# A hybrid vision block on one core: q and k projected once, 128 wide, scores as three 32-row products for two heads at a time, GpSimd's convolution taps in two runs ahead of its gathers

## The chip, the cores and the metric

The kernel runs on one core of a Trainium2 chip. All data is float32. The metric is the device time of one execution in microseconds (us). Three runs of the kernel before gave 1838.46, 1841.10 and 1843.31 us; the median is 1841.1 us. The profile comes from one further execution.

The engines are TensorE (PE; its weight loads are shown apart as PEld), VectorE (DVE), ScalarE (ACT), GpSimd (POOL) and SyncE (SP, which issues most DMAs). Each works through its own instructions in order, and semaphores join them.

## The reference, cut to what matters

```
x = x + window_attention(x) + dwconv5x5(v)        # per image of 8; 128 channels, 32 x 32
    # 256 windows of 2x2 pixels; each window attends to 4 chosen windows (16 keys), 8 heads
h = relu(dwconv3x3(fc1(x)));  x = x + fc2(h)      # 512 hidden channels
t = tokens(x)                                      # 1024 tokens, 128 wide
n = layernorm(t);  q, k, v = n@Wq+bq, n@Wk+bk, n@Wv+bv          # 4 heads of 32
s = softmax((q k^T) / sqrt(32) * mask) ; t = t + (s v) @ Wo + bo # mask: a band, (S-|i-j|)/S
n = layernorm(t);  t = t + mixture_of_8_experts(n)  # top 2, gelu
```

The 5x5 depthwise convolution of v is called LEPE in the kernel. The scores need more accuracy than one f32r product of q and k gives, so each of q and k is split into a high part (rounded to f32r) and a low part (the rest), and three products are added: high·high, high·low and low·high.

## The kernel before

**The loop.** The image is the unit of work. After a prologue for images 0 and 1, `stages_b_to_d(n, second, first)` runs for n = 0 to 7 (a loop for n = 0 to 5, then twice unrolled). It does, for image n, the 3x3 convolution (dw), fc2, a layernorm, the attention over 1024 tokens, the router and the experts; for image `second` = n+1 the second half of the window attention and LEPE; for image `first` = n+2 the first half of the window attention (projections, choice of windows). Each engine has its own code for these and its order is the order of that code. On PE it is the list `ORDER_B` made by `main_order()`, with LEPE groups put in ahead of the entries that `LEPE_BEFORE` names.

**The attention over tokens.** 32 units u: 8 tiles of 128 queries by 4 heads. For each unit PE makes 128 x 1024 scores in a PSUM tile `psB` (entry "scores"), DVE multiplies by the mask into `P` and finds the row maximum (L1112, a custom instruction, then L1120), ACT takes the exponential (L798), PE transposes P in eight pieces (entry "turned", L590), ACT copies the result to `PT` (L806), and PE multiplies by the values (`times_values`, L639; sums by L645 once in four units). PE's order is: turned u, scores u+3, values of an earlier unit. `psB` has three tiles, used in turn in the order of `ORDER_B`, so an entry waits until the one three places earlier has been read.

**q and k before.** For each head, q and k are projected by a 128 x 96 weight that holds the 32 columns three times. ACT writes a rounded copy to 96 rows of `STACKED` (L833), and DVE replaces 32 of these rows by the low part (L1159), so that one 96-row f32r product per half of the keys gives the sum of the three terms. That is eight entries (q, k by 4 heads) of two products each, with the scores of units 0 to 2 and "turned" 0 put in between.

**LEPE.** 25 taps plus the image itself (a "raster" product with the identity). For image 0 PE does all; later, PE does 15 taps and the raster as groups of 32 x 32 tiles (L500), and POOL the last 10 taps (`last_taps`, L1311 and L1314: multiply, then add into `XLEPE`) after its other work. `POOL_TAPS` is 10. PE's result goes through `LEPE_OUT`, then 16 DMAs (`spread_lepe`) into `XLEPE`, in which POOL's taps and the window attention's result are added too.

**POOL's order** for one image (`window_stage`): eight gathers of keys and values from a DRAM table (L1283; they wait for the table's store by SP), 16 products of keys (L1296, each summed by DVE at L988), value products and their sums (L1323, L1331), then the taps. DVE does all of these L988 sums (except some of image 0) ahead of its fc2 residual (L1140).

## Time and profile before

| what | us |
|---|---|
| median of the three runs | 1841.1 |
| the profiled execution | 1834.99 |
| its span | 1833.2 |
| one pass of the loop (n = 2: 601.0 to 809.2) | 208.2 |
| of it: attention over tokens (676.05 to 745.67) | 69.6 |

PE is busy 1594.0 us (87% of the span), DVE 1091.0, ACT 908.9, POOL 1148.6. A busy share is a mean over stages with different limits; which engine sets the end has to be read stage by stage, from what each engine waited for. In the rows below a line of the timeline gives the start from the beginning of the span, the time that the merged instructions took, the engine, the kernel line, operation, output<-inputs, shape, count, and in brackets the idle time ahead of it with what ended it ("issue": nothing that the profile shows). A plain float32 product of 512 columns stands as two records, an f32r product or a transpose as one.

### The profile page before, as it was taken

The numbers are of one execution on the slowest core, as the hardware profiler recorded it, in microseconds if no ns is written. First come the engines' busy times: TensorE is split into PE (matmuls) and PEld (weight loads), VectorE is DVE, ScalarE is ACT, GpSimd is POOL, SyncE is SP. The second block draws the span as 40 slices with busy tenths as digits, with TensorE's granted clock in tenths as the row PEclk, the third lists the DMA queues.
The fourth block names the chain that finished last, engine by engine and source line by source line (L and its number), as shares of the span: only waits on it lengthen the run. The fifth ranks groups of instructions, "written<-read, shape, count | busy, mean of one in ns | idle before, by whom it ended". The sixth has DMA issues, their size and how long they took to land.

```text
span 1833.2 us, 47362 instructions
## 1 busy us (share of the span) xinstructions
PE 1594.0 (87%) x19136; PEld 1025.1 (56%) x19136; DVE 1091.0 (60%) x2405; ACT 908.9 (50%) x1241; POOL 1148.6 (63%) x653
## 2 busy tenths in 40 slices
PE   2807889899999989899899989899898989898988
PEld 1503447565666557565566647565565647664665
DVE  3493677555755576555765667565765667432754
ACT  0001269433973269433873259523883349533962
POOL 2593999269972899269971899359981899400000
PEclk9658889999999999999999999999999989899998
DMA  3303000040003000040002100031002100000000
GB/s 124 128 12 119 22 13 2 1 152 14 2 2 126 27 13 2 1 140 25 1 2 98 56 13 2 1 129 33 6 2 71 70 12 2 1 13 1 1 1 12
DMA packets 32316, 66.49 MB, mean 36 GB/s; under 512 B 6241, under 2 KB 19553, under 8 KB 31969
## 3 DMA queue, kind: packets, MB, share of 16 engines
q0 software_dynamic: 9216, 33.56, 5.2%
q1 hardware_dynamic: 22880, 29.80, 5.1%
q8 instruction: 164, 2.69, 0.6%
q14 instruction: 56, 0.45, 0.1%
HBM read 46.56 MB, written 12.58 MB: 32 GB/s over the span
## 4 chain that ended last, share of the span: by engine, by line
PE 68%; DVE 10%; ACT 10%; issue 6%; POOL 5%; SPq 1%; DVEq 0%; DMA 0%; ACTq 0%; POOLq 0%
PE psB L433 17%; PE psB L590 10%; PE psB L561 8%; PE psA L500 6%; PE psA L639 6%; PE psB L608 6%; ACT P L798 3%; PE psB L570 3%; ACT PT L806 3%; DVE STACKED L1159 2%; PE psA L448 2%; POOL KV L1296 2%; DVE TN L1100 2%; PE psB L575 2%; DVE P L1112 1%
## 5 line engine op out<-in xcount | busy, mean ns | idle before, releaser
L1112 DVE CUSTOM_DVE_ANT_0 P<-psB,W 128x1024 f32<-128x1024 f32 x256 | 313.6, 1225 | 143.6 <-PE psB L433 116.7
L1296 POOL TENSOR_TENSOR KV<-KVSEL,Q 128x1024 f32<-128x1024 f32 x120 | 284.4, 2410 | 37.8 <-DVE S L988 22.9
L798 ACT ACTIVATE P<-P,NEGMAX 128x1024 f32<-128x1024 f32 x256 | 293.9, 1148 | 18.3 <-DVE NEGMAX L1120 17.0
L590 PE MATMUL psB<-W,P 128*128 128x128 f32 x2048 | 282.8, 281 | 15.8 <-ACT P L798 13.4
L1331 POOL TENSOR_TENSOR PROD<-PROD 128x1024 f32<-128x1024 f32 x180 | 276.3, 1535 | 14.1
L590 PEld LDWEIGHTS psB<-W,P 128*128 128x128 f32 x2048 | 227.0, 142 | 81.3 <-issue 41.6
L806 ACT ACTIVATE PT<-psB 128x1024 f32<-128x1024 f32 x256 | 261.8, 1023 | 12.1 <-PE psB L590 8.8
L433 PE MATMUL psB<-TN,W 128*128 128x512 f32 (+1 forms) x512 | 250.4, 623 | 12.3 <-DVEq L1162 9.2
L1283 POOL DMA_INDIRECT KVSEL<-window_table,CHOSEN x64 | 60.5, 945 | 309.7 <-DMA window_table<-KV 292.6
L433 PE MATMUL psB<-STACKED 96*128 96x512 f32 x512 | 190.2, 453 | 18.2 <-DVEq L1163 18.2
L1228 DVE SCALAR_TENSOR_TENSOR PT<-psB,PT 128x128 f32<-128x128 f32 x512 | 138.2, 343 | 112.3 <-PE psB L608 112.0
L1314 POOL TENSOR_TENSOR XLEPE<-XLEPE,KV 128x1024 f32<-128x1024 f32 x70 | 167.9, 2399 | 5.8
L561 PE MATMUL psB<-H_PAD,DIAG 32*32 32x512 f32 x4608 | 164.0, 617 | 3.4 <-ACTq L754 2.6
L639 PE MATMUL psA<-PT,V 128*32 128x128 f32 x4096 | 159.9, 278 | 3.3 <-issue 2.2
L853 ACT ACTIVATE P<-psB,W 128x1024 f32<-128x1024 f32 x64 | 71.3, 1114 | 168.6 <-PE psB L433 168.6
L433 PEld LDWEIGHTS psB<-TN,W 128*128 128x128 f32 (+1 forms) x512 | 87.9, 185 | 112.7 <-issue 79.6
L500 PE MATMUL psA<-V_PAD,W 32*32 32x256 f32 x3872 | 134.4, 400 | 14.7 <-issue 10.4
L639 PEld LDWEIGHTS psA<-PT,V 128*32 128x32 f32 x4096 | 97.9, 109 | 82.3 <-issue 82.3
L608 PEld LDWEIGHTS psB<-W,P 128*128 128x128 f32 x1024 | 125.3, 195 | 29.5 <-issue 29.5
L561 PEld LDWEIGHTS psB<-H_PAD,DIAG 32*32 32x32 f32 x4608 | 106.2, 105 | 52.2 <-issue 20.0
L767 ACT ACTIVATE PT<-psB,DW_COLS 128x512 f32<-128x512 f32 x64 | 40.5, 683 | 185.6 <-PE psB L561 183.7
L608 PE MATMUL psB<-W,P 128*128 128x128 f32 x1024 | 126.6, 279 | 3.8 <-ACT PT L859 2.4
(127 smaller groups left out, 2211.7 us busy)
## 6 DMA issues: line engine op xcount, KB each, us to landing
window_table<-KV SPq DMA_DIRECT2D x8, 1024.0 KB, 5.7
X<-x_by_window_dram SPq DMA_DIRECT2D x8, 512.0 KB, 5.0
XLEPE<-x_dram SPq DMA_DIRECT2D x8, 512.0 KB, 4.1
XLEPE<-P SPq DMA_DIRECT2D x128, 32.0 KB, 1.9
out_dram<-PT SPq DMA_DIRECT2D x8, 512.0 KB, 3.5
W<-packed_dram SPq DMA_DIRECT2D x1, 3714.5 KB, 11.5
KVSEL<-window_table,CHOSEN POOLq DMA_INDIRECT x64, 6.2
FC<-packed_dram SPq DMA_DIRECT2D x8, 64.0 KB, 2.1
```

The costliest lines, as they stand in the source:

```text
L433: mm = pe.matmul(ps[:, h * HALF:(h + 1) * HALF], lhs, rhs[:, h * HALF:(h + 1) * HALF], **kw)
L500: mm = pe.matmul(psA[b][32 * c:32 * c + 32, 256 * a:256 * a + 256], weights, values, start=tap == 0, stop=tap == TAPS5)
L561: mm = pe.matmul(banks[q][32 * j:32 * j + 32], DIAG[rows, TAPS3 * (2 * i + parity) + tap, :], H1_PAD[rows, parity, 16 * top + dy:16 * top ...
L590: mm = pe.transpose(ps[:, t * 128:(t + 1) * 128], P[:, i % P_BUFFERS, t * 128:(t + 1) * 128], ident)
L608: mm = pe.matmul(ps[:, t * 128:(t + 1) * 128], HG[:, i % 2, t * 128:(t + 1) * 128], w("w2", 128 * i, 128 * i + 128), **whole)
L639: pe.matmul(psA[s][rows, 0:128], V[:, t, rows], PT[:, (HEADS_C * c + h) % TURNED_BUFFERS, t, :], start=t == 0, stop=t == TT - 1)
L798: act.activation(P[:, b, :], P[:, b, :], ACT.Exp, bias=NEGMAX[:, b, 1:2], accum_out=L[:, q, h:h + 1]).then_inc(p_ready, 1)
L806: act.activation(PT[:, u % TURNED_BUFFERS].rearrange("k t q -> k (t q)"), psB[s][:], ACT.Copy).then_inc(b_free[s], 1)
L1112: dve.tensor_tensor_reduce(P[:, b, :], ps[:], w("band", at, at + TOK), 1.0, -3.0e38, ALU.mult, ALU.max, NEGMAX[:, b, 0:1]).then_inc(free, 1)
L1296: pool.tensor_tensor(PRODUCTS[i % 2].rearrange("p (k c) -> p k c", c=C), KVSEL[:, t, keys, 0:C], Q[:, t, q, :].unsqueeze(1).broadcast_to([ ...
L1314: pool.tensor_tensor(acc, acc, product, ALU.add).then_inc(lepe_done, 1)
L1331: pool.tensor_tensor(into, PROD[:, 0:keys * C], PROD[:, keys * C:2 * keys * C], ALU.add).then_inc(value_step, 1)
```

## The change

- **q and k.** `QK_W` holds Wq and Wk once, 128 x 128 each. Two new entries ("qk", half) project q and k for all heads, 512 tokens at a time. ACT writes `Q_HIGH` and `K_HIGH` (128 x 512 each), DVE writes `Q_LOW` and `K_LOW`. "qk" 0 waits for the first half of the layernorm alone. Scores 0 and 1 come ahead of the entry "v".
- **Scores.** An entry "scores" l is now half of the keys for two heads of a query tile: six f32r products, three terms by two heads, each with 32 rows. The two heads stand in different 32-row strips and write different PSUM banks. There are still 32 entries and their places in the attention are the same. DVE takes each entry in two pieces of 128 x 512 and joins the maxima of the two halves; `P` gets a fourth buffer.
- **LEPE.** POOL takes 14 taps. They are run ahead of the gathers of the same image (`first_taps`), into `POOL_LEPE` (half of `PROD`), which first gets the raster by DMA; after the eighth tap POOL waits until the router's weights of an earlier image are ready (`comb_ready`), except for image 1. PE adds `POOL_LEPE` as its raster product, which is now the first of each pass, and so waits for all taps of that image. PE's groups fall from 32 to 24 per image.
- **fc2** waits for its input in four pieces instead of for all of it, and no LEPE groups stand right ahead of it.
- **Values for LEPE** (`a_values`): PE's two products move from the experts to behind scores 4 and 5; their evacuation moves from ACT to DVE. For image 1 they move ahead of image 0's window exponentials.
- `LEPE_OUT` has its own memory; four small DMAs and six small copies are added to the set-up.

```diff
-    order += ["fc2", ("centred", 0, 0), ("centred", 0, 1), ("var", 0, 0), ("var", 0, 1), "v"]
-    for h in range(HEADS_C):
-        order.append(("q", h))
-        if h == 3:
-            order.append(("turned", 0))
-        order.append(("k", h))
-        if 0 < h:
-            order.append(("scores", h - 1))
+    order += ["fc2", ("centred", 0, 0), ("centred", 0, 1), ("var", 0, 0), ("var", 0, 1), ("qk", 0), ("qk", 1)]
+    order += [("scores", 0), ("scores", 1), "v", ("scores", 2)]
...
-POOL_TAPS = 10
+POOL_TAPS = 14
+TAPS_BESIDE_ATTENTION = 8
-LEPE_BEFORE = {("dw", 0, 0): 6, ("dw", 1, 0): 6, "fc2": 6, ("centred", 0, 0): 5, ("var", 0, 0): 3, "v": 6}
+LEPE_BEFORE = {("dw", 0, 0): 6, ("dw", 1, 0): 7, ("centred", 0, 0): 4, ("var", 0, 0): 2, ("qk", 0): 5}
+VALUES_BEHIND_SCORES = (4, 5)
...
                 elif kind == "fc2":
                     for k in range(4 * PAIRS):
+                        if k % 2 == 0:
+                            pe.wait_ge(h2_ready, 2 * PAIRS * n + k // 2 + 1)
...
-                    mm = two_halves(ps, QS[0:96, h, q * 128:(q + 1) * 128].bitcast(F32R),
-                                    KS[0:96, h].bitcast(F32R), **whole)
+                    pair, half = divmod(i, 2)
+                    q, first_head = pair // 2, 2 * (pair % 2)
+                    terms = ((Q_HIGH, K_HIGH), (Q_HIGH, K_LOW), (Q_LOW, K_HIGH))
+                    for k, (queries, keys) in enumerate(terms):
+                        for j in range(2):
+                            rows = slice(CH_C * (first_head + j), CH_C * (first_head + j + 1))
...
+                            a_values(first, VALUES_BEHIND_SCORES.index(name[1]))
...
+                    if k == TAPS_BESIDE_ATTENTION and not isinstance(m, int):
+                        pool.wait_ge(comb_ready, m - 1)
...
             def window_stage(m):
 
+                first_taps(m)
                 for t in range(WTILES):
                     gathers(m, t)
...
-                last_taps(m)
```

How the order of instructions moves at three places:

PE, in the attention, from one unit's values to the next (L590/L612 are the transposes, L639/L661 the values, L433 on STACKED and L607 the scores). Before:

```order
L433 MATMUL psB<-STACKED 128x512 x2
L639 MATMUL psA<-PT,V 32x128 x8
L536 REGISTER_ALU
L590 MATMUL psB<-W,P 128x128 x8
L546 REGISTER_ALU
L433 MATMUL psB<-STACKED 128x512 x2
L639 MATMUL psA<-PT,V 32x128 x8
```

After:

```order
L661 MATMUL psA<-PT,V 32x128 x8
L549 REGISTER_ALU
L559 REGISTER_ALU
L612 MATMUL psB<-W,P 128x128 x8
L607 MATMUL psB<-K_HIGH,Q_HIGH 128x512 x2
L607 MATMUL psB<-K_LOW,Q_HIGH 128x512 x2
L607 MATMUL psB<-K_HIGH,Q_LOW 128x512 x2
L661 MATMUL psA<-PT,V 32x128 x8
```

Between the transposes and the values stand three pairs of products with 32 rows where one pair with 96 rows stood.

PE, from the layernorm to the first scores (L582 are the values for the attention, TN the normalised tokens). Before:

```order
L582 MATMUL psB<-W,TN 128x128 x8
L546 REGISTER_ALU
L433 MATMUL psB<-TN,W 96x512 x6
L546 REGISTER_ALU
L433 MATMUL psB<-TN,W 96x512 x2
L534 ISA
L433 MATMUL psB<-STACKED 128x512 x2
L433 MATMUL psB<-TN,W 96x512 x2
```

After:

```order
L513 MATMUL psA<-V_PAD,W 32x256 x40
L593 MATMUL psB<-TN,QK_W 128x512 x2
L559 REGISTER_ALU
L593 MATMUL psB<-TN,QK_W 128x512 x2
L547 REGISTER_ALU
L607 MATMUL psB<-K_HIGH,Q_HIGH 128x512 x2
L607 MATMUL psB<-K_LOW,Q_HIGH 128x512 x2
L607 MATMUL psB<-K_HIGH,Q_LOW 128x512 x2
```

Four projection products stand where sixteen stood, scores follow at once, and the values come behind scores 1.

POOL, from the end of image 0's values (L1337/L1381) to the gathers for image 1 (the DMA row). Before:

```order
L1331 TENSOR_TENSOR Q<-PROD 128x128
L1337 TENSOR_TENSOR Q<-Q,SUMS 128x512
L1283 DMA KVSEL<-window_table,CHOSEN 128x1024 x8
L1296 TENSOR_TENSOR KV<-KVSEL,Q 128x1024 x16
L1323 TENSOR_TENSOR PROD<-KVSEL,S 128x2048
```

After (the two rows L1353 and L1356 stand there fourteen times in all; the first of them and, behind the last, the gathers are shown):

```order
L1381 TENSOR_TENSOR Q<-Q,SUMS 128x512
L1353 TENSOR_SCALAR KVSEL<-V_PAD,W 128x1024
L1356 TENSOR_TENSOR PROD<-PROD,KVSEL 128x1024
...
L1356 TENSOR_TENSOR PROD<-PROD,KVSEL 128x1024
L1321 DMA KVSEL<-window_table,CHOSEN 128x1024 x8
L1334 TENSOR_TENSOR KV<-KVSEL,Q 128x1024 x16
L1367 TENSOR_TENSOR PROD<-KVSEL,S 128x2048
```

The fourteen taps stand ahead of the gathers of the same image, where no tap stood.

## Rows read from the trace of the kernel before

**Rows 1.** Windows: us, PE, PEld, DVE, ACT, POOL busy (instructions), clock, DMA share, GB/s.

```profile
680.00:720.00 40.00, 39.54 (x500) 28.80 (x502) 29.33 (x73) 39.73 (x60) 37.63 (x25) 1.00 0.01 2
773.00:803.00 30.00, 30.00 (x154) 20.55 (x155) 16.78 (x59) 10.72 (x12) 11.37 (x10) 1.00 0.53 190
```

**Rows 2.** Timeline of PE's weight loads in the attention of n = 2.

```profile
682.33 0.86 PEld L590 LDWEIGHTS psB<-W,P 128*128 128x128 f32 x8 [0.83 <-ACT P L798]
...
712.02 0.86 PEld L590 LDWEIGHTS psB<-W,P 128*128 128x128 f32 x8 [0.20 <-issue]
712.85 0.30 PEld L433 LDWEIGHTS psB<-STACKED 96*128 96x128 f32 x2
713.52 0.38 PEld L639 LDWEIGHTS psA<-PT,V 128*32 128x32 f32 x16 [0.36 <-issue]
714.09 0.86 PEld L590 LDWEIGHTS psB<-W,P 128*128 128x128 f32 x8 [0.20 <-issue]
...
731.58 0.86 PEld L590 LDWEIGHTS psB<-W,P 128*128 128x128 f32 x8 [0.95 <-ACT P L798]
```

**Rows 3.** Timeline of PE: the first scores product alone, and the pair merged.

```profile
685.33 0.48 PE L433 MATMUL psB<-STACKED 96*128 96x512 f32 x1
...
685.33 0.71 PE L433 MATMUL psB<-STACKED 96*128 96x512 f32 x2
```

**Rows 4.** Timeline of weight loads where the shape of the tile changes.

```profile
738.08 0.86 PEld L590 LDWEIGHTS psB<-W,P 128*128 128x128 f32 x8 [0.20 <-issue]
739.11 0.38 PEld L639 LDWEIGHTS psA<-PT,V 128*32 128x32 f32 x16 [0.17 <-issue]
...
772.92 1.86 PEld L618 LDWEIGHTS psB<-W,PT 8*128 8x128 f32 x16 [0.55 <-issue]
```

**Rows 5.** Timeline of PE: fc1's products (128 rows) and fc2's (64 rows).

```profile
615.82 3.70 PE L433 MATMUL psB<-XR,W 128*128 128x512 f32 x8
...
634.74 7.14 PE L570 MATMUL psB<-PT,FC 64*128 64x512 f32 x32
```

**Rows 6.** Timeline behind the first layernorm, and the page's group of the score scaling.

```profile
652.66 2.05 PE L582 MATMUL psB<-W,TN 128*128 128x128 f32 x16 [0.36 <-DVEq L1101]
...
657.80 1.28 DVE L1159 SCALAR_TENSOR_TENSOR STACKED<-psB,W,STACKED 32x1024 fp32r<-32x1024 f32 x1 [0.43 <-ACT STACKED L833]
...
L1112 DVE CUSTOM_DVE_ANT_0 P<-psB,W 128x1024 f32<-128x1024 f32 x256 | 313.6, 1225 | 143.6 <-PE psB L433 116.7
```

**Rows 7.** Timeline: six LEPE groups on PE, and DVE's fc2 residual.

```profile
619.45 2.85 PE L500 MATMUL psA<-V_PAD,W 32*32 32x256 f32 x96
...
641.93 0.75 DVE L1140 SCALAR_TENSOR_TENSOR XR<-psB,W,XR 128x512 f32<-128x512 f32 x1 [5.74 <-PE psB L570]
```

**Rows 8.** Timeline of POOL and DVE around n = 0; two taps; a DMA group of the page.

```profile
141.28 1.06 POOL L1337 TENSOR_TENSOR Q<-Q,SUMS 128x512 f32<-128x512 f32 x1
171.46 0.97 POOL L1283 DMA_INDIRECT KVSEL<-window_table,CHOSEN  x1 [29.13 <-DMA window_table<-KV]
221.84 1.64 DVE L1140 SCALAR_TENSOR_TENSOR XR<-psB,W,XR 128x512 f32<-128x512 f32 x2
...
713.70 1.15 POOL L1311 TENSOR_SCALAR KV<-V_PAD,W 128x1024 f32<-128x1024 f32 x1 [0.20 <-POOL XLEPE L1314]
...
717.53 1.14 POOL L1311 TENSOR_SCALAR KV<-V_PAD,W 128x1024 f32<-128x1024 f32 x1 [0.21 <-POOL XLEPE L1314]
...
XLEPE<-x_dram SPq DMA_DIRECT2D x8, 512.0 KB, 4.1
```

**Rows 9.** Timeline of the prologue: SP's set-up DMA, POOL's first value product.

```profile
14.64 0.42 SPq L404 DMA_DIRECT2D PROD<-packed_dram  x1
...
92.55 4.26 POOL L1323 TENSOR_TENSOR PROD<-KVSEL,S 128x2048 f32<-128x2048 f32 x1 [9.23 <-ACT S L744]
```

**Rows 10.** Timeline: the router's last step on DVE, POOL's next gathers.

```profile
765.49 0.23 DVE L1220 TENSOR_TENSOR PT<-PT 128x64 f32<-128x64 f32 x1
...
789.16 0.99 POOL L1283 DMA_INDIRECT KVSEL<-window_table,CHOSEN  x1 [41.31 <-DMA window_table<-KV]
```

More of the change, by code:

```diff
@@ L370, in spread_lepe @@
                 sp.wait_ge(lepe_copied, 2 * (m + 1))
+                if not (isinstance(m, int) and m == 0):
+                    fence(sp)
+                    sp.wait_ge(x1_ready, m)
                 for a in range(LEPE_PASSES):
@@ L475, in lepe_taps @@
             def lepe_taps(m, groups):
+                image_0 = isinstance(m, int) and m == 0
+                last_tap = (LEPE_GROUPS if image_0 else SHARED_GROUPS)[-1][1]
+                raster = XLEPE if image_0 else POOL_LEPE
                 for a, tap in groups:
-                    if (a, tap) == LEPE_GROUPS[0]:
+                    if (a, tap) == (0, RASTER):
                         pe.wait_ge(diag_ready, 8)
@@ L512, in a_first_half @@
                         a_project(m, t, p)
-                for h in range(2):
-                    a_values(m, h)
             def emit(name, n):
@@ L682, in stages_b_to_d @@
                             a_logits(first)
-                        if name == ("hidden", 3):
-                            for h in range(2):
-                                a_values(first, h)
+                        if name[0] == "scores" and name[1] in VALUES_BEHIND_SCORES:
+                            a_values(first, VALUES_BEHIND_SCORES.index(name[1]))
                     if name == ("hidden", 1):
@@ L694, in _ @@
             a_first_half(0)
+            for h in range(2):
+                a_values(0, h)
             lepe_taps(0, LEPE_GROUPS)
+            for h in range(2):
+                a_values(1, h)
             for t in range(WTILES):
@@ L821, in stages_b_to_d @@
                     deviation(0, half, n)
+                for half in range(2):
+                    s = RING_B.slot(("qk", half))
+                    act.wait_ge(b_ready[s], RING_B.turn(("qk", half), n))
+                    for j, high in enumerate((Q_HIGH, K_HIGH)):
+                        act.activation(high[:, half * HALF:(half + 1) * HALF].bitcast(F32R), psB[s][:, j * HALF:(j + 1) * HALF],
+                                       ACT.Identity, bias=QK_COLS[:, j:j + 1]).then_inc(high_ready, 1)
                 if second is not None:
@@ L862, in stages_b_to_d @@
                     gelu(e)
-                    if first is not None and e == 3:
-                        a_values(first)
                     if second is not None and e - 2 in (NEXT_IMAGE, NEXT_IMAGE + 1):
@@ L1146, in stages_b_to_d @@
                     normalise(0, half)
-                run(steps, 1)
+                for half in range(2):
+                    ps, free = arrived(("qk", half))
+                    for j, (high, low) in enumerate(((Q_HIGH, Q_LOW), (K_HIGH, K_LOW))):
+                        dve.wait_ge(high_ready, 2 * (2 * n + half) + j + 1)
+                        link(dve.scalar_tensor_tensor(out=low[:, columns(half)].bitcast(F32R), in0=ps[:, columns(j)],
+                                                      scalar=QK_COLS[:, j:j + 1], in1=high[:, columns(half)],
+                                                      op0=ALU.add, op1=ALU.subtract))
+                    dve.sem_inc(free, 1)
+                    dve.sem_inc(qk_ready, 1)
+                for l in range(2):
+                    scale_scores(l)
                 ps, free = arrived("v")
@@ L1171, in stages_b_to_d @@
                         attended(u // HEADS_C - 2)
+                    if first is not None and u in VALUES_BEHIND_SCORES:
+                        values(first, VALUES_BEHIND_SCORES.index(u))
                     if u == PROJECTED + 3:
@@ L1320, in values @@
                 pool.wait_ge(e_ready, WTILES * m + t + 1)
+                if t == 0 and not (isinstance(m, int) and m == 0):
+                    pool.wait_ge(pool_lepe_read, m)
                 for q in range(PX):
```

187 lines of the change are left out of this document (100 added, 87 removed).

## The prediction

> **What bounds the kernel now.** I read the busy table by stage first, then the timeline of each stage, then the waits at its ends. In the attention PE is busy 39.54 of 40 us and ACT 39.73, and in the experts PE 30.00 of 30 [rows 1]. Two engines at full share call for the timeline. There PE's loads run from one unit's transposes to the next in 2.07 us (712.02 to 714.09), and each gap but one stands as "issue": PE waits for nobody [rows 2]. The step falls into 0.83 for the transposes (the scores' load follows at once), 0.67 for two scores products with a gap of 0.36 behind them, and 0.57 for the values with a gap of 0.20. ACT shows as the cause only now and then, as at 731.58, where 0.95 stands instead of 0.20 [rows 2]. So PE's own pace sets the attention, with ACT close behind: what PE gains there beyond a few per cent ACT would keep, but what PE loses is lost in full. In the experts a PE product saved is saved in full too. Two stages have other bounds: the stretch between the first layernorm and the steady attention is a chain through PE, ACT and DVE, and in n = 0 everything waits for POOL, since DVE's fc2 residual at 221.84 starts without an idle gap, behind the last of POOL's key products [rows 8].
>
> **The scores.** Two facts are needed: what an f32r pass of 512 columns takes, and what a change of tile shape costs. One product alone spans 0.48 us and two together 0.71, so the second ends 0.23 behind the first [rows 3]. That is the time of a pass. Two heads in different strips should share a pass: fc2's 32 records with 64 rows, in two strips, take 7.14, 0.223 each, while fc1's 128-row records of the same 512 columns take 3.70 for eight, 0.46 each [rows 5]. So an entry is three passes instead of two: +0.23. Behind the transposes the 96-row product's load starts 0.83 after the first of their loads [rows 2], but the load of the 128 x 32 tile, where no scores stand between, starts 1.03 after it [rows 4]: a change of shape costs 0.20. Products of 8 rows that follow products of 128 rows have a gap of 0.55 too [rows 4], so a change of the row count alone also costs. No row shows 128 x 128 followed by 32 x 128; the bounds are 0 and 0.20, and I take 0.20, as the 8-row case is nearest. The gaps behind the scores and the values stay. A step becomes 2.07 + 0.23 + 0.20 = 2.50. It counts for units 4 to 28, 25 steps: the earlier ones hide in the start-up chain, and the last three have no scores behind them. 25 x 0.43 = 10.75, less the 0.75 that the wait for ACT at 731.58 gives back when ACT has slack: +10.0 an image, **+80** for eight.
>
> The Trainium skill, page "TensorEngine Tiling (Array Packing)", section "Key Properties", says that changing the tiling mode, and not just the tile, drains the engine. The 0.55 and the 1.03 agree with it. By it the 0.20 stays in the sum; without it the sum would be 40 less.
>
> **q, k and the start of the attention.** Before, the values' products start at 652.66 [rows 6] and the transposes of unit 4, the first in steady pace, at 682.33 [rows 2]: 29.7 us, most of it eight rounds of ACT's copy and DVE's 1.28 us low part [rows 6]. After, four float32 products of 0.86 to 0.93 [rows 5] take 3.5. ACT and DVE work behind them in halves; a DVE piece of 512 columns costs 0.75 [rows 7], and the last low part comes 2.7 after the last product: 6.2. Scores 1 and its scaling take 3.2 more: 9.4. A scaling of 1024 columns costs 1.225 [rows 6], and 1.28 against 0.75 prices 512 columns at 0.53, so a piece costs 0.69 and an entry 1.5 to 1.9 with the maxima. Then DVE has the values' bias (1.25), a sum of the window attention (1.5) and scores 2 (1.5) to do before the tile that unit 1's transposes need is free: 13.7. Units 1 to 3 take 2.9, 2.9 and 1.9 (each of the first two with one `a_values` product of 0.9): unit 4 starts about 21.3 us behind the start, **-8.4** an image, -9.3 in n = 6 and 7, which have no `a_values`: **-69**. This is an estimate with many links; I give it 1.5 us an image either way.
>
> **dw to the layernorm, n = 1 to 6.** Six LEPE groups take 2.85 [rows 7], 0.475 each. Between the second dw and "var" 14 groups become 6 and one moves ahead of dw: 7 x 0.475 = 3.3, of which a part hid under ACT's evacuation. Between 2.3 and 3.3 I take -2.7; n = 7 has no LEPE and gains about 2 from fc2's earlier start. **-18.** The cover is DVE's idle time of 5.74 ahead of the fc2 residual [rows 7], which also pays for the next item; past it POOL's products would bind.
>
> **Experts.** Two products of 0.93 leave a stage that PE fills: -1.9 in n = 0 to 5, **-11**. Their price in the attention is counted above.
>
> **POOL.** In the loop the 14 taps cost nothing. Two taps start 3.83 apart [rows 8]. The second run of six takes 23.0 and can start at 765.7, when the router is done; the gathers behind it start at 789.16 in any case, as POOL has sat idle for 41.31 waiting for the table [rows 10]. So it ends at 788.7, with 0.4 us and the remaining 1.1 of DVE's idle time to spare. In n = 0 there is no such cover. POOL is free at 142.3, the raster lands 4.1 after its DMA is issued, and 14 taps of 3.83 are 53.6: the gathers, now queued behind the taps, start at about 200.4 instead of 171.46, **+29** [rows 8]. Behind them in POOL's queue are all 16 key products, DVE's sums wait for these, and its residual, which waited for nothing else at 221.84, moves by as much. PE waits for the taps as well, ahead of its first dw; its work up to fc2 is some 40 us and ends inside POOL's.
>
> **Prologue.** Four more DMA issues of 0.42 [rows 9] and six small copies: +2.5. Image 0's exponential now stands behind `a_values` of image 1 in ACT's queue, so behind two PE products and two evacuations. POOL waited 9.23 for that exponential [rows 9], so there is no cover: +3.5, between 1.9 (two products at the pace above) and 4.7 (at half that pace and an evacuation). **+6.**
>
> **Sum.** 80 - 69 - 18 - 11 + 29 + 6 = +17, of which I keep +16, as the last steps lose some of their overlap. The profiled execution took 1834.99, so 1851; it lies 6.1 under the median of the runs, so on their scale 1841.1 + 16 = **1857 us**, 0.9% slower. The gain in the start-up chain is real, and the longer step gives it back over 25 units.
>
> **Rivals.**
> 1. *No price for the change from 128 to 32 rows*: the scores' loads follow the transposes at once, as the 96-row loads do now. Each step is 0.20 shorter, 25 x 8 x 0.20 = 40: 1817, faster. For it: 96 rows cost nothing [rows 2]. Against it: the 0.55 of the 8-row products [rows 4]. 0.20.
> 2. *The scores arrive too late for ACT.* The first unit of a pair now needs both halves. From the transposes two units earlier it is 1.03 + 0.3 + 0.7 on PE, 1.2 on DVE, 1.4 on ACT: 4.6 of the 5.0 that two steps take. If hand-overs add a microsecond, each pair is 0.5 longer: 12.5 x 8 x 0.5 = 50, so 1907. 0.10.
> 3. *The two heads don't run side by side*: three more passes of 0.23 a step, 0.69 x 25 x 8 = 138: 1995. Against it stand fc2's pairs [rows 5]. 0.06.
> 4. *n = 0 hides its taps* because less waits for POOL there than I read: 1828. 0.04. The row at 221.84 speaks against it.
> 5. *The second run of taps holds up DVE*, whose copy of the window residual into the stream now falls under it; if that delays the table by a tap, 3.8, past the spare 1.5, five or six images lose 2.3: +14 on the forecast, 1871. The Trainium skill, page "SBUF — State Buffer", section "Who interferes with whom", says that a DVE copy between two SBUF tiles and a GpSimd operation can shut each other out for a whole instruction; no row here has that copy beside a tap. Inside the forecast's own range.
>
> **How the numbers follow.** The forecast has 0.60, with its own range 1843 to 1871 (the start-up term moves it by 12, the last rival by 14). About 0.3%, 5.5 us, can be told from no change. Faster than 1835.6: nearly all of rival 1, most of rival 4 and the forecast's edge, 0.24. Within: a sixth of the forecast and bits of the rivals, 0.12. Slower: 0.64. From 1812 to 1905 the range leaves out the lower third of rival 1, half of rival 2 and rival 3, 0.18.
>
> **What would show it.** In the profile after: L612's loads 2.50 apart with three pairs of L607 between, 0.23 from pair to pair (0.69 in all), and a gap of some 0.2 between transposes and scores; if that gap is missing, rival 1. If L612 waits for ACT in every second unit, rival 2. The loads of the two heads within 0.02 of each other, otherwise rival 3. POOL's first gathers for image 1 at about 206 (200.4 and the prologue), DVE's residual of n = 0 near 257. A pass of the loop should last about 205, so 3 less than 208.2. What would make the forecast wrong most easily is the start-up chain: unit 4 more than 3 us off.

## The result, and the profile after

The changed kernel takes **1880.0 us** (median of four runs, 1879.7 to 1881.1) against 1842.0 of the kernel before in the same comparison: 1.0185 times as long, 95% interval 1.0149 to 1.0221. It is slower, as forecast, but by 38 us where the forecast had 16. The profiled execution took 1879.7 us with this span:

```profile
span 1877.9 us, 47878 instructions
PE 1614.1 (86%) x19072; PEld 1034.6 (55%) x19072; DVE 1066.8 (57%) x2915; ACT 857.2 (46%) x1185; POOL 1247.2 (66%) x709
```

The attention is as the prediction drew it. Here is PE's timeline in n = 2 (start, length, engine, line, operation, tiles, shapes, count), to be set beside [rows 2, 3], with one row of its weight loads with the gap ahead of the scores:

```profile
740.41 1.09 PE L612 MATMUL psB<-W,P 128*128 128x128 f32 x8
741.44 0.51 PE L607 MATMUL psB<-K_HIGH,Q_HIGH 32*128 32x512 f32 x2
741.77 0.40 PE L607 MATMUL psB<-K_LOW,Q_HIGH 32*128 32x512 f32 x2
742.01 0.40 PE L607 MATMUL psB<-K_HIGH,Q_LOW 32*128 32x512 f32 x2
742.34 0.64 PE L661 MATMUL psA<-PT,V 128*32 128x128 f32 x16
742.91 1.09 PE L612 MATMUL psB<-W,P 128*128 128x128 f32 x8
743.93 0.19 PEld L607 LDWEIGHTS psB<-K_HIGH,Q_HIGH 32*128 32x128 f32 x2 [0.17 <-issue]
```

From transposes to transposes 2.50 us pass. Each row "x2" is two heads in one pass, the next pass follows 0.24 to 0.33 us behind, and between transposes and scores stands a gap of 0.17 that was not there. The start of n = 0 is as drawn too. PE waits for GpSimd's taps, the gathers come behind them, and DVE's residual behind those [rows 8]:

```profile
202.18 1.10 PE L513 MATMUL psA<-PROD,W 32*32 32x256 f32 x16 [32.68 <-POOL PROD L1356]
202.86 0.99 POOL L1321 DMA_INDIRECT KVSEL<-window_table,CHOSEN  x1 [0.83 <-POOL PROD L1356]
253.39 0.74 DVE L1174 SCALAR_TENSOR_TENSOR XR<-psB,W,XR 128x512 f32<-128x512 f32 x1
```

What the prediction had not looked at is the loop's end. Here is PE there, before (n = 1) and after (n = 2), each from the last expert on; in brackets is the idle time ahead:

```profile
596.79 2.51 PE L608 MATMUL psB<-W,P 128*128 128x128 f32 x21
601.02 2.41 PE L500 MATMUL psA<-V_PAD,W 32*32 32x256 f32 x78 [1.72 <-issue]
603.79 1.37 PE L500 MATMUL psA<-V_PAD,W 32*32 32x256 f32 x17 [0.35 <-issue]
```

```profile
845.73 2.06 PE L630 MATMUL psB<-W,P 128*128 128x128 f32 x17
851.54 1.10 PE L513 MATMUL psA<-PROD,W 32*32 32x256 f32 x16 [3.75 <-issue]
852.37 4.55 PE L513 MATMUL psA<-V_PAD,W 32*32 32x256 f32 x80
856.43 12.00 PE L574 MATMUL psB<-H_PAD,DIAG 32*32 32x512 f32 x288
```

The idle time is 3.75 us instead of 1.72, and the 80 LEPE products behind it (counted in records; a plain float32 product leaves two) take 4.55 us where 78 took 2.41. The windows around it (us, busy time of PE, PEld, DVE, ACT, POOL with instructions, granted clock, DMA share, GB/s) show why: PE gets 1.2 GHz (0.50) until 861, where before it got that from 604 to 607.4 only:

```profile
604.00:607.40 3.40, 3.40 (x68) 2.10 (x58) 2.00 (x3) 0.00 (x0) 2.66 (x2) 0.51 0.02 5
607.40:611.00 3.60, 3.60 (x126) 2.80 (x120) 2.23 (x2) 0.00 (x0) 3.60 (x2) 1.00 0.02 5
```

```profile
847.80:851.50 3.70, 0.00 (x0) 0.00 (x0) 3.48 (x11) 0.00 (x0) 3.53 (x2) 0.92 0.00 0
851.50:854.00 2.50, 2.46 (x48) 1.49 (x56) 2.28 (x5) 0.00 (x0) 1.36 (x2) 0.50 0.02 7
857.50:861.20 3.70, 3.70 (x81) 1.92 (x65) 1.67 (x2) 0.00 (x0) 3.70 (x3) 0.50 0.00 0
861.20:865.00 3.80, 3.80 (x135) 2.72 (x106) 1.99 (x2) 0.00 (x0) 3.80 (x2) 1.00 0.19 58
```

The idle time belongs to one instruction, the branch back to the loop's start. These rows list it for the kernel before (L701) and after (L726): count, shortest, median and longest in ns, first and last start. The shortest, 82 and 83, is the last one, which falls through:

```profile
L701 PEldq COMPARE_BRANCH  x6: 82/3368/3577, 389.2 to 1429.6; - x6
```

```profile
L726 PEldq COMPARE_BRANCH  x6: 83/5037/5299, 422.5 to 1480.6; - x6
```

A taken branch took 3.4 us before and takes 5.0 now, 2 of which the expert products still queued hide. While it waits, instructions come by DMA: the DMA view from the branch's issue to PE's next product (845.7 to 851.5) lists two queues (packets, MB, share of 16 engines), the gathers' last packets and the instructions:

```profile
q0 software_dynamic: 131, 0.45, 19.1%
q8 instruction: 2, 0.03, 4.1%
```

In the kernel before the same stretch (597.2 to 601.0) has one instruction packet and no gather. Counted from the load of unit 31's transposes, the gathers end at 61.3 to 62.0 us before and at 62.2 to 63.3 now. The branch is issued at 62.4 to 63.3 before and at 60.9 now, because the experts became 1.95 us shorter while the gathers ended about 1 us later. The Trainium skill, page "Runtime: NRT & Kernel Launch", section "Instruction fetch mechanics", says that code is fetched in blocks of 256 instructions and that a taken branch to code outside the fetched blocks must wait for a DMA. The 3.4 us and the q8 packet agree with it. That the gathers lengthen the wait had to be tried.

Where the 44.7 us between the two profiled executions (1835.0 and 1879.7) came from, by unit 0's transposes of each image:

| stretch | forecast | measured |
|---|---|---|
| start to unit 0 of n = 0 | +26.6 | +25.6 |
| five looped passes | -15 | +16.6 |
| pass n = 5, no branch | -3.9 | -6.4 |
| n = 6 to n = 7 | -1.3 | +3.0 |
| n = 7 to the end | +10 | +6.0 |

The pass that runs out of the loop shows what the change does when no branch comes between: in n = 5 the LEPE groups follow the experts at once and dw runs at 2.4 GHz.

```profile
1482.57 0.66 PE L513 MATMUL psA<-PROD,W 32*32 32x256 f32 x16
1483.03 2.39 PE L513 MATMUL psA<-V_PAD,W 32*32 32x256 f32 x80
1485.19 9.75 PE L574 MATMUL psB<-H_PAD,DIAG 32*32 32x512 f32 x288
```

That pass takes 201.2 us, a looped one 211.6. Per pass, the trace gives PE 20.5 us at 1.2 GHz and 14.9 us without a product in the looped ones, 6.8 and 11.0 in n = 5. Half of the 13.7 us between these, since a stretch at half the clock loses half of itself, and the 3.9 us less without a product make 10.8, where the two passes differ by 10.4. Pass n = 5 lacks one more thing, the first half of the window attention for a next image. In the kernel turned behind fc1(3), below, pass n = 4 has that work and no taken branch, and it takes 202.0 us; so the missing work is not the reason. Two questions were open: what makes the branch long, and whether the branch is what the looped passes lose.

### The profile page after: what moved, and what is told of

It is laid out like the page before. It is cut to its first block, busy times and chain, and to the rows that moved or that the text cites. A ratio compares the mean times of both kernels' runs of the same rounds, so it can differ in the third digit from the quotient of the medians.

```text
span 1877.9 us, 47878 instructions
## 1 busy us (share of the span) xinstructions
PE 1614.1 (86%) x19072; PEld 1034.6 (55%) x19072; DVE 1066.8 (57%) x2915; ACT 857.2 (46%) x1185; POOL 1247.2 (66%) x709
## 4 chain that ended last, share of the span: by engine, by line
PE 73%; DVE 8%; POOL 7%; issue 5%; ACT 4%; SPq 1%; DMA 1%; DVEq 0%; ACTq 0%; POOLq 0%
PE psB L612 12%; PE psB L607 11%; PE psB L440 8%; PE psB L574 8%; PE psA L661 7%; PE psA L513 6%; PE psB L630 6%; PE psB L585 3%; POOL PROD L1356 2%; PE psA L455 2%; POOL KV L1334 2%; PE psB L590 2%; POOL PROD L1375 1%; PE psB L588 1%; PE psA L461 1%
## 5 line engine op out<-in xcount | busy, mean ns | idle before, releaser
L1140 DVE CUSTOM_DVE_ANT_0 P<-psB,W 128x512 f32<-128x512 f32 x512 | 340.9, 687 | 210.4 <-PE psB L607 190.2
L612 PE MATMUL psB<-W,P 128*128 128x128 f32 x2048 | 285.8, 283 | 22.8 <-DVE NEGMAX L1140 14.8
L612 PEld LDWEIGHTS psB<-W,P 128*128 128x128 f32 x2048 | 229.1, 143 | 94.2 <-issue 78.9
L1353 POOL TENSOR_SCALAR KVSEL<-V_PAD,W 128x1024 f32<-128x1024 f32 x98 | 114.5, 1168 | 206.7 <-DVEq L1255 160.0
L1356 POOL TENSOR_TENSOR PROD<-PROD,KVSEL 128x1024 f32<-128x1024 f32 x98 | 232.1, 2369 | 8.2
L574 PE MATMUL psB<-H_PAD,DIAG 32*32 32x512 f32 x4608 | 170.3, 643 | 4.0 <-ACTq L777 2.6
L661 PE MATMUL psA<-PT,V 128*32 128x128 f32 x4096 | 160.4, 279 | 3.2 <-issue 2.2
L1003 DVE TENSOR_REDUCE S<-KV 128x64 f32<-128x1024 f32 x64 | 77.5, 1219 | 122.9 <-POOL KV L1334 120.2
L661 PEld LDWEIGHTS psA<-PT,V 128*32 128x32 f32 x4096 | 98.1, 109 | 82.4 <-issue 82.4
L607 PE MATMUL psB<-K_HIGH,Q_HIGH 32*128 32x512 f32 x512 | 128.4, 498 | 14.9 <-DVEq L1189 14.9
L440 PE MATMUL psB<-TN,W 128*128 128x512 f32 x256 | 135.0, 654 | 0.0
L1367 POOL TENSOR_TENSOR PROD<-KVSEL,S 128x2048 f32<-128x2048 f32 x32 | 118.2, 3693 | 15.5 <-ACT S L767 11.2
```

Source lines behind the costliest of these rows:

```text
L440: mm = pe.matmul(ps[:, h * HALF:(h + 1) * HALF], lhs, rhs[:, h * HALF:(h + 1) * HALF], **kw)
L574: mm = pe.matmul(banks[q][32 * j:32 * j + 32], DIAG[rows, TAPS3 * (2 * i + parity) + tap, :], H1_PAD[rows, parity, 16 * top + dy:16 * top ...
L607: mm = pe.matmul(ps[:, j * HALF:(j + 1) * HALF], queries[rows, q * 128:(q + 1) * 128].bitcast(F32R), keys[rows, half * HALF:(half + 1) * H ...
L612: mm = pe.transpose(ps[:, t * 128:(t + 1) * 128], P[:, i % P_BUFFERS, t * 128:(t + 1) * 128], ident)
L661: pe.matmul(psA[s][rows, 0:128], V[:, t, rows], PT[:, (HEADS_C * c + h) % TURNED_BUFFERS, t, :], start=t == 0, stop=t == TT - 1)
L1140: scaled = dve.tensor_tensor_reduce(P[:, b, columns(half)], ps[:, columns(j)], w("band", at, at + HALF), 1.0, -3.0e38, ALU.mult, ALU.max, ...
```

## The experiments

**Two prices of the step.** The first kernel leaves out the third term of the scores, the second runs one term over all 128 rows.

```
-  terms = ((Q_HIGH, K_HIGH), (Q_HIGH, K_LOW), (Q_LOW, K_HIGH))
+  terms = ((Q_HIGH, K_HIGH), (Q_HIGH, K_LOW))          # two_terms
+  terms = ((Q_HIGH, K_HIGH),)                          # rows128
-  rows = slice(CH_C * (first_head + j), CH_C * (first_head + j + 1))
+  rows = slice(0, 128)                                 # rows128
```

> The changed kernel without the third term of the scores (low part of q times high part of k is left out, so the scores are a little less exact): two passes instead of three. Theory (third pass 0.23 us a step, no other effect): the step falls from 2.63 to 2.40 on average, unit 4 to unit 29 from 65.75 to 60.0 us, and the time by 8 x 5.75 = 46 to about 1834. Rival (ACT or DVE sets the pace by now): less than 3 us an image.

> The changed kernel with one term of the scores only, and that over all 128 rows (so the scores mix the heads and are wrong): two f32r products of 512 columns behind each other, 0.23 each, as much product time as the kernel with two terms has, but in the tile shape of the transposes, 128 x 128. Theory (0.20 us a step is the price of the change from 128 to 32 rows): unit 4 to unit 29 falls to 55.7, what it was before, and the time to about 1800. Rival (the added 0.20 comes from the two heads side by side or from the halves of the keys): 60, as with two terms of 32 rows.

The loads of the transposes and the scores in the two kernels, one step each:

```profile
706.82 0.86 PEld L612 LDWEIGHTS psB<-W,P 128*128 128x128 f32 x8 [0.20 <-issue]
707.84 0.18 PEld L607 LDWEIGHTS psB<-K_HIGH,Q_HIGH 32*128 32x128 f32 x2 [0.17 <-issue]
709.08 0.86 PEld L612 LDWEIGHTS psB<-W,P 128*128 128x128 f32 x8 [0.20 <-issue]
```

```profile
702.32 0.86 PEld L612 LDWEIGHTS psB<-W,P 128*128 128x128 f32 x8 [0.20 <-issue]
703.15 0.30 PEld L607 LDWEIGHTS psB<-K_HIGH,Q_HIGH 128*128 128x128 f32 x2
704.39 0.86 PEld L612 LDWEIGHTS psB<-W,P 128*128 128x128 f32 x8 [0.20 <-issue]
```

The steps are 2.26 and 2.07 us. So the third pass costs 0.24 of the 2.50 and the change from 128 to 32 rows 0.19; what is left is the step of the kernel before. The gap of 0.17 ahead of the scores' first load goes with the 32 rows. (With 128 rows the two products also no longer run side by side; that this costs nothing is read from the place of the gap, not from a run of its own.) Unit 4 to unit 29 took 60.2 and 56.0 us (65.75 with all of it). The times, one run each, were 1821 and 1775, 15 and 27 us lower than the steps explain (8 x 5.5 and 8 x 9.8); where that rest comes from stays open.

**What makes the branch long: gathers later, gathers shorter.** The first kernel is the one before with a useless GpSimd product ahead of the gathers; the second is the changed one with two gathers cut to a quarter.

```
+  if not isinstance(m, int):                            # late_gathers
+      pool.tensor_tensor(PROD[:, 0:BAND], w("band"), w("band"), ALU.mult).then_inc(delayed, 1)
+      pool.wait_ge(delayed, m - 1)
```

```
+  part = 1 if t == 1 and s >= 2 and not isinstance(m, int) else PX     # fewer_gathers
-  KVSEL[:, t, PX * s:PX * (s + 1), :].rearrange("p x c -> p (x c)"), None, table,
+  KVSEL[:, t, PX * s:PX * s + part, :].rearrange("p x c -> p (x c)"), None,
+  table if part == PX else table.rearrange("w (p f) -> (w p) f", p=PX),
```

> The kernel before, with one useless POOL product of 1920 columns (about 3.5 us) ahead of the gathers in each looped pass, so that they land 3.5 us later against PE. Theory: the last gathers then land 2 to 3 us behind the issue of PE's back branch, as in the changed kernel; the branch should take about 5 us instead of 3.33 to 3.58, and the stretch at the half clock behind it should grow from 3.4 to about 10 us, so the way from the last expert to the first dw product from 5.1 to 8 or more: up to 5 x 3 = 15 us slower, less where the pass waits for something else further on. Rival (the branch is longer in the changed kernel because its program is laid out otherwise, not because of the gathers): the branch stays at 3.3 to 3.6 us.

> The changed kernel, where in the looped passes the last two of the eight gathers fetch a quarter of their bytes (so the window attention of those images is wrong). No engine has an instruction more or less and PE's program is the same to the last instruction; only the traffic ends some 3 to 4 us earlier, ahead of PE's back branch, which is issued 60.9 us behind unit 31 while the last gathers landed at 62.2 to 63.3. Theory (the landing gathers hold up the branch's code): the branch takes 3.3 to 3.6 us instead of 4.5 to 5.3, the stretch at the half clock behind it shrinks from 10.2 to 3.4 us, the way from the last expert to the first dw product falls from 8.4 to about 5, and the time by 5 x 3 to 5 x 4, to 1860 to 1866. Rival (the layout of PE's loop makes the branch longer: with two terms of the scores the same landing gathers gave a branch of only 3.8 to 4.2 us): the branch stays over 4.5 us and the time over 1875. Between them, 4 us and 1868 to 1873, if both count.

The branches of the two, as above:

```profile
L702 PEldq COMPARE_BRANCH  x6: 83/4647/5758, 389.9 to 1453.7; - x6
```

In the kernel with the later gathers the taken branches took 5.76, 4.57, 4.72, 4.01 and 5.30 us, and the time rose to 1866.6, 1.0138 times the kernel before (1.0103 to 1.0173). In the one with the shorter gathers they took 3.35 to 3.68 instead of 4.5 to 5.3. So landing gathers lengthen the branch, in either kernel: shown from both sides.

But the second kernel was not measurably faster than the changed one: 1880.6 us, ratio to the kernel before 1.0163 (1.0104 to 1.0223), against 1.0185 (1.0149 to 1.0221). What failed in this expectation is the step from the branch to the time. The idle time behind the experts fell to 2.42 us and the stretch at 1.2 GHz behind it from 10.2 to 6.8. In exchange the start-up chain of the attention, which ran at 2.4 GHz there in the changed kernel, fell to 1.2. The same windows behind unit 0 of n = 2, shorter gathers first, then the changed kernel:

```profile
711.00:714.00 3.00, 3.00 (x14) 2.01 (x12) 0.80 (x2) 1.02 (x1) 2.77 (x5) 0.50 0.00 0
714.00:717.70 3.70, 3.70 (x12) 2.24 (x10) 2.61 (x8) 1.25 (x2) 3.62 (x2) 0.50 0.02 4
```

```profile
711.00:714.00 3.00, 3.00 (x19) 1.85 (x17) 1.51 (x5) 1.58 (x2) 2.92 (x2) 1.00 0.00 0
714.00:717.70 3.70, 3.70 (x40) 2.38 (x39) 2.90 (x11) 3.64 (x6) 3.54 (x3) 1.00 0.00 0
```

From unit 0 to unit 4 the kernel with the shorter gathers needed 16.6 us instead of 13.2. The sum at 1.2 GHz in a pass is 20.5 us as before, and a pass takes 211.6 as before. So the length of the branch alone doesn't decide.

**Another place for the branch.** The loop of PE was turned, with the same instructions in the same order: its end stands behind fc1(3), or ahead of the router. First and last passes are written out around it.

```
+  cut = ORDER_B.index("router")            # turn_router; ("dw", 1, 0) in turned_loop
+  head, tail = ORDER_B[:cut], ORDER_B[cut:]
+  stages_b_to_d(0, 1, 2, head)
-  with pe.Fori(0, IMAGES - 2) as n:
-      stages_b_to_d(n, n + 1, n + 2)
+  with pe.Fori(0, IMAGES - 3) as n:
+      stages_b_to_d(n, n + 1, n + 2, tail)
+      stages_b_to_d(n + 1, n + 2, n + 3, head)
+  stages_b_to_d(IMAGES - 3, IMAGES - 2, IMAGES - 1, tail)
...
```

> The changed kernel with PE's loop turned: the same instructions in the same order, but the loop's end stands behind fc1(3), eight products of 0.46 us, instead of behind the last expert, and the first and the last passes are written out around it. Theory (the branch at the loop's end): PE's back branch took 5.06 us in the changed kernel against 3.33 before, because the last gathers are still landing when it is issued; PE stands idle for 3.7 us and then works 10.2 us at the half clock, so the way from the last expert to the first dw product is 8.4 us in a looped pass and 2.4 in the one pass that runs through without a branch. With the branch elsewhere it should be near 2.4 to 3 in every pass: 5 passes x 5.4 to 6 and some of the start-up chain's half clock (1.7) behind it, so 27 to 40 us less, 1840 to 1853, and no branch over 4 us or no idle time behind it. Rival (POOL's longer program or the waits added ahead of the LEPE groups set the pace of a pass): a pass stays at 211.6 and the time within 5 us of 1880.

> The changed kernel with PE's loop turned at another place: the loop's end stands behind the logits of the next image's routing, ahead of the router, where PE waits for the second layernorm (idle 1.52 to 1.64 us each time at 795 to 801 us) and where the products behind it are long (0.12 to 0.9 us each). Theory: a back branch costs PE two things, the branch itself (3.4 to 3.6 us where no gathers land, of which the products still queued hide 2) and, where 0.03 us products follow, a second gap of 2.6 us in which PE runs out of instructions, as it did 68 products behind the branch when the loop was turned behind fc1(3); both together make PE idle for 3.8 us and let its clock fall for 10 us. Here the branch falls into idle time and long products follow, so no second gap: each of the five passes should get near the one that runs through, 201 to 205 us from T0 to T0 instead of 211.6, and the time 1830 to 1850. Rival (the instructions behind any branch arrive too slowly, wherever it stands): passes of 209 or more, 1865 to 1875 as with the other turn.

The first gave 1871.9 us, ratio 1.0156 (1.0121 to 1.0190), not clear of the changed kernel's 1.0185: the branch took 3.4 to 3.6, and the way from the experts to dw fell to 2.5, but the idle time came back further on, in a second gap, 68 products behind the branch. The second gave 1862.8, ratio 1.0105 (1.0061 to 1.0148), which is clear of it. It has such a second gap too, here after 3 products. PE behind the branch, turned at fc1(3) and turned at the router:

```profile
865.54 2.37 PE L513 MATMUL psA<-V_PAD,W 32*32 32x256 f32 x68 [1.21 <-issue]
870.48 1.95 PE L513 MATMUL psA<-V_PAD,W 32*32 32x256 f32 x28 [2.56 <-issue]
```

```profile
793.38 0.49 PE L615 MATMUL psB<-W,TN 128*128 128x8 f32 x3 [2.17 <-DVEq L1134]
796.27 2.94 PE L615 MATMUL psB<-W,TN 128*128 128x8 f32 x13 [2.39 <-issue]
```

No releaser is named ("issue"), which fits an engine that has run out of instructions. The first expectation did not foresee this gap; the second put it down to the products being short, and the gap behind three long ones refutes that.

**Where the code lies.** 32 useless products (8 columns each) ahead of the loop, where PE waits for GpSimd anyway, in the kernel turned at the router and in the changed kernel.

```
   ps, done = open_a(("qkv", t, p), m)
+  if isinstance(m, int) and (m, t, p) == (1, 0, 0):
+      for _ in range(32):
+          pe.matmul(ps[:, 0:8], X[:, at:at + 128], w("wqkv", 0, 8), **whole)
```

> The kernel with the loop turned at the router and 32 useless small products (8 columns, written over by the next product) ahead of PE's loop, where PE waits for POOL anyway. They change nothing but where the loop's instructions lie. In the kernel with the turned loop PE ran out of instructions a second time, for 2.1 to 2.4 us, after only 3 products behind the branch, in the loop turned behind fc1(3) after 68, and with PE taking image 1's taps, which makes only the code ahead of the loop longer, not at all. Theory (code comes in blocks, and the loop's start lay at the end of one): the second gap is gone, the way from unit 31 to the last expert falls from 67.5 to 63.6 us in the four looped passes, and the time by 10 to 20 us against the kernel with the turned loop, to 1843 to 1853. Rival (the second gap has to do with the data of n = 0 or the state of POOL): gap and time stay, 1860 to 1865.

> The changed kernel with its loop as it was, and 32 useless small products ahead of it, as in the kernel that was padded before, so that the loop's instructions lie elsewhere in memory while the gathers land as they did. Theory (the gathers): the branch stays at 4.5 to 5.3 us and the time within 5 us of 1880. Rival (the layout): the branch falls to 4 us or less, or a second gap comes, and the time moves by 10 us or more.

With the turned loop the second gap is gone (the router's 16 products stand in one row) and the time is 1851.6 us, ratio 1.0020 (0.9988 to 1.0052), 0.8% less than without padding. Its four looped passes take 203.1 to 204.9 us, the "about 205" of the prediction. The forecast held, though unit 31 to the last expert fell to 63.4 to 64.7 rather than to 63.6 throughout. In the changed kernel the same padding did the reverse. The branch became shorter (3.3 to 4.2 us) with the gathers landing as before, a second gap came, after 11 products, and the time rose to 1896.0, ratio 1.0254 (1.0219 to 1.0289):

```profile
863.98 0.64 PE L516 MATMUL psA<-PROD,W 32*32 32x256 f32 x11 [2.36 <-issue]
866.47 0.64 PE L516 MATMUL psA<-PROD,W 32*32 32x256 f32 x3 [1.85 <-issue]
```

So my rival, the layout, holds beside the gathers. How the two share the 5.0 us can be read from the instruction queue, q8. It moves blocks of 16 KB (0.02 MB), 164 of them in the changed kernel; PE's 39,300 products, loads and sequencer instructions make 240 a block. In the padded changed kernel, from the branch's issue to PE's next product (859.5 to 863.9), the DMA view has one block beside the landing gathers, where the changed kernel had two:

```profile
q0 software_dynamic: 115, 0.39, 22.0%
q8 instruction: 1, 0.02, 1.9%
```

The packets one by one, in us from the issue of the branch:

| kernel, issue of the branch | gathers end | blocks: start (length) | branch |
|---|---|---|---|
| before, 597.25 | -1.30 | -1.02 (1.08), +1.04 (0.95) | 3.33 |
| changed, 845.73 | +1.65 | +0.89 (1.82), +1.02 (2.00) | 5.06 |
| shorter gathers, 849.40 | -0.40 | -1.27 (0.93), +1.34 (0.92) | 3.68 |
| padded changed, 859.56 | +1.58 | +1.00 (1.32) | 3.67 |
| later gathers, 389.85 | +2.15 | +1.59 (1.58), +1.80 (2.08) | 5.76 |

In the changed kernel a block is due at the loop's end in any case: in n = 5, where the branch falls through, one starts 0.82 behind its issue. With the gathers out of the way it starts 1.0 to 1.3 us ahead of the branch. With the gathers landing it moves beside the branch's own block, and the slower of the two takes 2.0 to 2.1 us instead of about 1. The 5.0 us need both: with the gathers out of the way, or with the code moved so that no block is due there, the branch takes 3.3 to 4.2. (With the later gathers the two longest branches have two blocks at once; in the other three the branch's own block starts 1.6 to 2.3 us behind the issue instead of 1.0.) The second gap is a wait for the block after that: in every pass of the three kernels above that have the gap, PE resumes 1.2 to 1.5 us behind the end of the next block. So where the loop's start lies decides whether the code comes in one wait or two. No row shows an instruction's address.

**The kernel before with its loop turned**, the same edit at the router:

> The kernel before with PE's loop turned in the same way, at the router. In the kernel before, the way from the last expert to the first transposes of the next image took 70.6 us in the looped passes and 70.4 in the pass without a branch, so if the layout of the loop is the reason that the changed kernel lost, the same turn should give the kernel before little: 0 to 5 us (1837 to 1842) by the theory that something else binds there, up to 5 x 2.6 = 13 us (1829) if the idle time at the loop's end is saved.

The time is 1836.4 us, ratio 0.9975 (0.9952 to 0.9999): 4 us, inside the first case. So with the branch out of the way in both kernels and no second gap, the change costs 1.0020 / 0.9975, 0.45% or 8 us (1 to 16 by the two intervals); by the medians, from two comparisons, it is 15. The forecast's sum was 16, and the 38 measured are mostly the loop's end.

**The start of n = 0.** In the kernel turned at the router, PE takes all 25 taps of image 1.

```
+  if isinstance(n, int) and n == 0:
+      groups, counts = list(LEPE_GROUPS), LEPE_BEFORE_IMAGE_0
...
+  if isinstance(m, int):
+      pool.sem_inc(tap_ready, POOL_TAPS)
+      pool.sem_inc(lepe_done, POOL_TAPS)
+  else:
       first_taps(m)
```

> The kernel with the loop turned at the router, and for image 1 alone PE takes all 25 taps, so that GpSimd has none ahead of its gathers in n = 0. Theory (the 14 taps ahead of the gathers are what n = 0 lost): the gathers for image 1 start near 171 instead of 202.9, POOL's key products end some 25 to 30 us earlier, the first transposes of n = 0 come at 250 to 255 instead of 278.6, and the time is 24 to 29 us under that of the kernel with the turned loop alone; PE's 28 groups more, some 8 us, lie in its wait of 32.7 us for the taps. Rival (image 0's own stages set that start): less than 5 us.

The gathers wait for the table now, not for taps:

```profile
176.30 0.97 POOL L1330 DMA_INDIRECT KVSEL<-window_table,CHOSEN  x1 [31.38 <-DMA window_table<-KV]
```

Unit 0 of n = 0 comes at 252.4 us instead of 279.9, so the 27.5 that the taps cost come back. The time is 1820.5, ratio 0.9871 (0.9827 to 0.9915), **faster than both kernels**. It is 42 under the kernel turned at the router, more than forecast: the longer code ahead of the loop also removed the second gap, as padding does, and unit 31 to the last expert fell from about 67.5 to 63.6 us in four passes.

**Fewer changes of shape.** Units in pairs: two transposes, two scores, two parts of the values. paired stands on the kernel turned at the router, paired2 on the one with image 1's taps on PE.

```
-  for u in range(UNITS):
-      order.append(("turned", u))
+  for u in range(0, UNITS, 2):
+      order += [("turned", u), ("turned", u + 1)]
       if u + AHEAD < UNITS:
-          order.append(("scores", u + AHEAD))
+          order += [("scores", u + AHEAD), ("scores", u + AHEAD + 1)]
```

> The kernel with the loop turned at the router, and the attention in pairs of units: two units' transposes, then both halves of the next pair's scores, then two parts of the values' products, so that PE changes its tile shape three times in two units instead of six times; scores run four units ahead instead of three. Theory (a change of shape costs 0.17 to 0.20 us from the transposes to the scores, and the gaps behind scores and values were 0.36 and 0.20): three changes fewer in two units save 0.55 to 0.75 of 5.26 us, unit 4 to unit 29 falls from 65.75 to 57 to 59 us (ACT's 2.15 us a unit is the floor, 54), and the time by 50 to 70 us under that of the kernel with the turned loop alone. Rival (ACT or the hand-over from DVE sets the pace once PE is shorter, since ACT's two copies then come at once): 62 or more.

> The kernel with the loop turned at the router and image 1's taps on PE, and the attention in pairs again, with two repairs: in the first pair PE's order stays as it was (transposes 0, scores 3, transposes 1), and DVE scales both halves of a pair before it takes up the finished rows. In the first version a pair ran in 4.49 us where PE waited for nobody, but every second pair waited 0.5 to 0.6 us for a scores tile that DVE had not freed. Theory (that DVE order was the cause): unit 4 to unit 29 at 57 to 59 us instead of 65.75, and the time 40 to 60 us under that of the kernel with image 1's taps on PE, 1760 to 1780. Rival (ACT's copies, two in a row, hold up PE's tiles): 61 to 63 us, and 1795 to 1815.

The first missed: unit 4 to unit 29 at 62.3 to 65.6 us, because DVE took up finished rows between the halves of a pair and freed a scores tile late; 1868.9 us, ratio 1.0129 (1.0075 to 1.0182), with the second gap. The second, with that order mended, has its pairs 4.50 to 4.80 us apart in the steady part, instead of 5.0 to 5.2:

```profile
704.29 1.97 PE L614 MATMUL psB<-W,P 128*128 128x128 f32 x16
708.79 1.98 PE L614 MATMUL psB<-W,P 128*128 128x128 f32 x16
713.51 1.97 PE L614 MATMUL psB<-W,P 128*128 128x128 f32 x16
```

Unit 4 to unit 29 takes 60.1 to 61.8 in seven images (63.3 in n = 6), between theory and rival: three changes fewer save 0.5 us a pair, the low end. From unit 0 to unit 4 four of the eight images lose 3 to 4 us. The time is **1802.5 us, ratio 0.9759 (0.9694 to 0.9824)**, the fastest of the kernels that do all of the work. It is 18 us under the kernel with image 1's taps on PE, not 40 to 60, and lies in the rival's range; whether ACT's copies are the reason was not tried.

## Why the prediction was right and wrong

- **The scores (+80): right.** 2.50 a step as forecast, 0.24 and 0.19 for its two parts (0.23 and 0.20 forecast), +10.0 an image from unit 4 to unit 29 (+12.9 in n = 6, where 6.5 us of it ran at 1.2 GHz). Rivals 1, 2 and 3 fall by these rows alone. One of its supports does not bear the 0.20: the 0.55 ahead of the 8-row loads is mostly the length of the product before it. PE's own products follow each other there without a gap (four of 384 columns from 771.54 for 1.45, the 8-row ones from 772.92). The other, 1.03 against 0.83, does.
- **POOL in n = 0 and the prologue (+29, +6): right in the first, too large in the second.** Gathers at 202.9 (206 forecast), residual at 253.4 (257), unit 0 +25.6 (+26.6 with the start-up chain). The prologue gave +3.2, not +6: the last sum of image 0's values starts at 144.45 us (L1381) where it started at 141.28 (L1337). Rival 4 falls.
- **Experts (-11): right in size**, -1.95 a pass; but this gain is what moved the branch into the landing gathers. The prediction stopped at "a stage that PE fills" and didn't ask what comes next on PE.
- **Start-up chain and dw to the layernorm (-69, -18): about right in sum, not in its parts, and without the clock.** From the first dw load to unit 4 a looped pass went from 78.9 to 70.6 us, -8.3 where the two terms make -11.1. The looped pass has 10.2 us at 1.2 GHz behind the loop's start instead of 3.4 at most, which is 3.4 us; with those it would have been -11.7. The chain alone, from the first product of q and k to unit 4, took 25.2 us where the sum had 21.3, so unit 4 is more than 3 us off, the prediction's own sign of being wrong. Of the 25.2, 6.8 ran at 1.2 GHz (3.4 in most passes before); in n = 7, with 3.4, the chain took 20.7 (20.4 forecast). The other term was too small: from the first dw load to the first of these products n = 6, which is reached without a branch, gained 6.9 us where the forecast had 2.7, and n = 7 gained 5.5 where it had 2.
- **The step that failed is the looped pass, "about 205".** It took 211.6. The sum has no term for the loop's end: the way from the last expert to the first dw load went from 5.1 to 8.3 us, +3.3, and the clock behind it took about 3 more. 5 x 6.3 = 32 us are a little more than all that was missed (44.7 - 16 = 28.7 between the profiled executions); the other lines of the table above come to about -3. With the branch elsewhere and no second gap the passes came out at 203.1 to 204.9.
- **Rival 5 (taps holding up DVE's copy)** didn't occur at its price: in n = 2 one tap's product took 1.67 us instead of 1.12 beside that copy, and the gathers started 0.84 behind the last tap.
- **The range** held the time by luck: the mechanism that brought it there was not among the rivals.

What stays open: why the clock of the start-up chain falls in one kernel and not in another with the same products and nearly the same waits.

## What to carry to other kernels

When a stage ahead of a loop's end gets shorter, look at what the branch back meets: what is still landing, and how many long products are queued to hide it. Put the loop's end where the engine waits anyway, look for a second gap behind it (long products did not prevent it), move the code by a few dummy instructions if there is one, and compare two versions of a kernel there before you judge either. A gain that leaves PE idle at another moment can be taken back by the clock, so sum the time at 1.2 GHz over a whole pass, not over the stage that was changed.

## What the runs showed of the hardware

- A taken branch on PE took 3.3 to 3.9 us with no gathers landing and 3.3 to 5.8 with them; one that falls through took 0.08. Alone, an instruction block of 16 KB took about 1 us; the slower of two that moved together took 2.0 to 2.1 in the changed kernel.
- Behind it PE could run out of instructions a second time, for 1.1 to 2.8 us, after 3, 11 or 68 products, until 1.2 to 1.5 us behind the end of the next block, or not at all; 32 products ahead of the loop made the gap go in one kernel and come in another, for -0.8% and +0.7%.
- In the changed kernel the difference between two passes was well described by PE's idle time plus half of its time at 1.2 GHz: 211.6 us with 14.9 and 20.5, 201.2 with 11.0 and 6.8.
- Two 32-row f32r products of 512 columns in different strips ran in one pass (0.24); a change from 128 x 128 to 32 x 128 tiles cost 0.19.
